# A deformable convolution and a mixture of experts in one kernel: last group cut in two, its sort and the tiles before it moved to earlier slots

## The edit

The last group of four supers (28 to 32) becomes two groups of two, each with 8 blocks of tokens and 12 tiles, 24 tiles in all where there were 20. The tiles of supers 20 to 24 are spaced 3.0 slots (3.55 before), those of 24 to 28 1.45 (2.2 before); the scatters of 20 to 24 go out in every slot (every second before), those of 24 to 28 did so already. The last super's second residual, norm, transposes, logits and top two run in slots 578 to 582 (580 to 590 before), its group's sort in 583 to 585 (591 to 595 before), and its scatters from 586 (596 before). The final gathers of supers 20 to 24 start at slot 567 at the earliest. By the schedule the program ends at slot 630 instead of 660.

```diff
-GROUPS = ((0, 4), (4, 8), (8, 12), (12, 16), (16, 20), (20, 24), (24, 28), (28, 32))
-STEPS = (3.55, 3.55, 3.55, 3.55, 3.55, 3.55, 2.2, 1.0)
-COMB_STEPS = (2, 2, 2, 2, 2, 1, 1, 1)
-SCATTERS = (24, 24, 24, 24, 24, 24, 24, 20)
-SCATTER_STEPS = (2, 2, 2, 2, 2, 2, 1, 0.5)
-SORT_IN = (0, 1, 0, 1, 0, 1, 0, 1)
+GROUPS = ((0, 4), (4, 8), (8, 12), (12, 16), (16, 20), (20, 24), (24, 28), (28, 30), (30, 32))
+STEPS = (3.55, 3.55, 3.55, 3.55, 3.55, 3.0, 1.45, 1.0, 1.0)
+COMB_STEPS = (2, 2, 2, 2, 2, 1, 1, 1, 1)
+COMB_FROM = (0, 0, 0, 0, 0, 567, 0, 0, 0)
+SCATTERS = (24, 24, 24, 24, 24, 24, 24, 24, 10)
+SCATTER_STEPS = (2, 2, 2, 2, 2, 1, 1, 1, 0.5)
+SORT_IN = (0, 1, 0, 1, 0, 1, 0, 1, 0)
...
+CLOSER = {SUM1: 2, POW: 3, NORM: 3, LOGIT: 6, TOP: 6}
+CLOSER_GROUP = {HOT: 7, COUNT: 7, TW: 8, STARTS: 8, PLACE: 8, POS: 9}
+CLOSER_TURN = 4
...
-        c = max(c + 1, int(x) + 13)
+        c = max(c + 1, int(x) + 13, COMB_FROM[g])
...
 def super_at(slot, step):
 
+    if slot == SLOTS + CLOSER.get(step, step):
+        return SUPERS - 1
     s, rest = divmod(slot - step - PAIRS, PAIRS)
-    return s if rest == 0 and 0 <= s < SUPERS else None
+    return s if rest == 0 and 0 <= s < SUPERS - 1 else None
+
+def turn_at(slot, k, later):
+
+    if slot == SLOTS + CLOSER_TURN + k:
+        return SUPERS - 1
+    s, rest = divmod(slot - TURN - 2 * k - later - PAIRS, PAIRS)
+    return s if rest == 0 and 0 <= s < SUPERS - 1 else None
...
 def group_at(slot, step):
 
-    return next((g for g in range(len(GROUPS)) if group_slot(g) + step == slot), None)
+    last = len(GROUPS) - 1
+    return next((g for g in range(last + 1) if group_slot(g) + (CLOSER_GROUP[step] if g == last else step) == slot), None)
...
-                    if (s := super_at(slot, TURN + 2 * k + 1)) is not None:
+                    if (s := turn_at(slot, k, 1)) is not None:
...
-                    if (s := super_at(slot, TURN + 2 * k)) is not None:
+                    if (s := turn_at(slot, k, 0)) is not None:
```

## The computation

```python
x = x + dcnv2(_ln_c(x), kernel, bias, offset_kernel, offset_bias)  # samples = xp[b, ys, xs]; bilinear sum; 3x3 conv
t = tokens(x); n = _ln_t(t)
rw, re = top_k(softmax(n @ router_w.T), 2); rw = rw / rw.sum(-1)
moe = n
for e in range(8):
    moe = moe + combine[:, e:e+1] * (gelu(n @ w1[e] + b1[e], approximate=False) @ w2[e] + b2[e])
out = t + moe
```

## The kernel as it stood

| | |
|---|---|
| median time, 3 runs | 2722.18 us (2716.98 to 2722.87) |
| profiled execution's own time | 2722.45 us |
| its span | 2720.6 us |
| TensorE (PE) busy | 2373.4 us, 87% |
| VectorE (DVE) busy | 1886.6 us, 69% |
| ScalarE (ACT) busy | 1565.0 us, 58% |
| GpSimd (POOL) busy | 1868.5 us, 69% |
| HBM traffic | 318 GB/s over the span |

### Its profile

How to read it: one execution, slowest core, us unless ns; L and a number is a source line. 1 busy time by engine, 2 the same in 40 slices (tenths; PEclk the granted TensorE clock), 3 DMA queues, 4 the chain that set the end, 5 groups by cost and what they waited for, 6 DMA issues and landing times. The chain is left out here.

```text
span 2720.6 us, 48441 instructions
## 1 busy us (share of the span) xinstructions
PE 2373.4 (87%) x14600; PEld 2117.6 (78%) x14600; DVE 1886.6 (69%) x5391; ACT 1565.0 (58%) x3763; POOL 1868.5 (69%) x1735
## 2 busy tenths in 40 slices
PE   6599999967998898989988998999988998899592
PEld 6589898956987787778877887888777877798482
DVE  2377979867876688768786778777866876675112
ACT  3355545533765576557665665666655664577383
POOL 1256656677767777777777777777777777774534
PEclk9799999988999999999999999999999999999896
DMA  7599999998989999999999999999999998996364
GB/s 225 170 401 394 389 396 380 318 338 296 349 304 328 341 363 333 320 334 363 338 335 327 369 339 335 334 364 339 344 329 331 358 340 298 317 365 206 129 184 130
DMA packets 367757, 867.48 MB, mean 319 GB/s; under 512 B 49032, under 2 KB 177288, under 8 KB 367248
## 3 DMA queue, kind: packets, MB, share of 16 engines
q0 software_dynamic: 190464, 671.20, 68.4%
q1 hardware_dynamic: 175776, 191.60, 20.8%
q10 hardware_dynamic: 1264, 1.59, 0.2%
HBM read 723.38 MB, written 140.85 MB: 318 GB/s over the span
## 5 line engine op out<-in xcount | busy, mean ns | idle before, releaser
L803 DVE SCALAR_TENSOR_TENSOR arena<-arena,plan_st 128x256 f32<-128x256 f32 x3456 | 1412.3, 478 | 435.0 <-ACT arena L519 431.9
L426 POOL DMA_INDIRECT arena<-corner_table,plan_st x1152 | 1261.5, 1095 | 459.4 <-issue 260.3
L874 PE MATMUL psum<-wc_sb,bt 128*128 128x256 f32 x4608 | 1140.8, 392 | 163.1 <-ACT bt L524 162.4
L874 PEld LDWEIGHTS psum<-wc_sb,bt 128*128 128x128 f32 x4608 | 859.6, 195 | 296.5 <-ACT bt L524 193.4
L519 ACT ACTIVATE arena<-arena,plan_st 128x256 f32<-128x256 f32 x1152 | 560.7, 506 | 654.8 <-DMA arena<-corner_table,plan_st 646.6
L958 PE MATMUL psum<-ident,arena 128*128 128x128 f32 x2304 | 354.8, 277 | 33.4 <-DVE arena L803 33.0
L958 PEld LDWEIGHTS psum<-ident,arena 128*128 128x128 f32 x2304 | 293.1, 144 | 103.5 <-DVE arena L803 45.2
L457 POOL DMA_INDIRECT yg<-ysort,pos x256 | 258.8, 1011 | 149.4 <-issue 71.5
L443 POOL DMA_INDIRECT usort<-arena,pos x256 | 275.2, 1075 | 109.5 <-issue 77.8
L524 ACT ACTIVATE bt<-psum 128x512 f32<-128x512 f32 x576 | 334.4, 581 | 18.8 <-PE psum L958 17.8
L918 PE MATMUL psum<-experts,tile_buf 128*128 x1280 | 322.6, 379 | 0.0
(11 more groups left out here) (102 smaller groups left out, 1418.9 us busy)
## 6 DMA issues: line engine op xcount, KB each, us to landing
xin<-usort SPq DMA_DIRECT2D x160, 256.0 KB, 6.5
ysort<-tile_buf SPq DMA_DIRECT2D x160, 256.0 KB
arena<-in_x SPq DMA_DIRECT2D x64, 512.0 KB, 10.5
corner_table<-arena SPq DMA_DIRECT2D x128, 256.0 KB, 6.9
arena<-corner_table,plan_st POOLq DMA_INDIRECT x1152, 7.1
out<-acc SPq DMA_DIRECT2D x128, 128.0 KB, 4.8
usort<-xin SPq DMA_DIRECT2D x40, 256.0 KB
experts<-in_wblk SPq DMA_DIRECT2D x1, 4108.0 KB, 16.5
```

What stands on the lines that cost most here:

```text
L426: pool.indirect_dma_start(ring[r], None, tables[s // BLOCKS], bass.IndirectOffsetOnAxis(ap=plan_st[:, v // HU, CORNERS, v % HU:v % HU + 1] ...
L803: dve.scalar_tensor_tensor(out=dst, in0=ring[(2 * slot + t) % RING][:, q * C:(q + 1) * C], scalar=plan_st[:, v // HU, q, v % HU:v % HU + 1 ...
L874: ins = pe.matmul(psum[:, h, t * C:(t + 1) * C], bt[:, q % 2, n:n + P], wc_sb[:, w:w + C], start=False, stop=k9 == TAPS - 1 and k == KC - ...
```

## On the chip

Change in run time: +2.0%.

The kernel became slower: 2777.09 us median (2771.18 to 2779.94, 4 runs) against 2721.18 us before, a ratio of 1.0205 with a 95% interval of [1.0184, 1.0226]. The profiled execution's span went from 2720.6 to 2769.3 us, 48.7 us more; it is the quickest of the four, so the trace shows 49 of the 56 us.

A forecast was written before the change was run, and what follows sets the result against it. GpSimd's issue of indirect transfers, then TensorE, limit slots 486 to 576, before a serial tail. Tail -82, moved tiles +40, scatters +8, final gathers +5: net -29 from 2722, 2693 us; predicted 2692, range 2668 to 2716.

The forecast's parts named there:

- The price of a tile: Last group's tiles in the tail: 4.6 us each, so 37 us less for 8 of its 20 tiles.
- The tail: After the convolution, some 235 us: loses 82 us in tiles, scatters, final gathers and sort chain; 5 us returns for gathers.
- The shorter sort chain: In the tail, the chain to the last group's sort gets shorter, saving 5 us.
- The 5 us for final gathers between the last scatters: In the tail, group 6's final gathers fall between the last scatters and add 5 us.
- The convolution's growth: Slots before 576: 13 more tiles add 40 us net, group 5's scatters in sixteen slots add 8 us.
- 40 us for moved tiles: Slots before 576 gain 13 tiles, 60 us of TensorE, some 20 us of it in idle time: +40 us.
- 8 for the scatters in every slot: Sixteen slots with group 5's scatters take 5.2 us instead of 4.0, the relief after only partly used: +8 us.
- the forecast's term of 20 us for tiles that fit into idle time: Before slot 576, some 20 of the 60 us of TensorE work for 13 added tiles fit where TensorE was idle.
- One reading: In the stretch from 2280 us, GpSimd's issue of indirect transfers, one per 1.3 us, is the limit.
- The rival that was named: Tiles at 1.45 slots cost 6.7 us, 87 us unhidden; sort stalls TensorE 15 us: about 2748 us; slower by over 0.2%: 0.08.

## Review

### Why the prediction was wrong

The prediction was 2692 us, 29 us faster; the kernel takes 2777.09 us, 56 us slower (49 us in the profiled execution). Two things went wrong, and each is shown by a run: 12 tiles that were placed where they take 10 us each instead of 4.6, and tiles that were moved into a stretch in which TensorE had no room.

**The main cause: tiles in adjacent slots that share one set of PSUM banks.** PSUM, the memory for TensorE's products, has eight banks in this kernel, and a tile uses three. The change places the 12 tiles of supers 28 to 30 in slots 575 to 586, one per slot, where all but the last still use the same three banks. There a tile takes 10 us, as both of its products wait until ScalarE has emptied a bank for TensorE, and ScalarE's next steps wait for these products. With these 12 tiles started at slot 586, where a second set of banks is free and the last sort is behind them, the kernel takes 42 us less (1.0052 [1.0031, 1.0072] of the kernel before, instead of 1.0205). With nothing changed but the second set, opened at slot 580 and so for seven of the 12 tiles, it takes 26 us less: that much is shown for the banks alone, and how the other 16 us divide between the banks and the place beside the sort is open. With the tiles of supers 24 to 28 at 2.0 slots, which puts the 12 tiles at slot 586 too and takes six tiles out of the convolution, it takes 2720.91 us, the time of the kernel before. And the kernel before, held to one set of banks, goes to 2839.64 us (one execution), 10.4 us for each of its last 20 tiles.

**The price of a tile was the step that failed.** The prediction took 4.6 us for every tile, from the last 20 tiles of the kernel before. For tiles in adjacent slots that price holds only with two sets of banks. It took for granted that the tiles of the first half would pass beside the sort of the second as the tiles there had done before; they ran at about 10 us each and held up the sort and the scatters, which stand in the same slots. The tail was forecast 77 us shorter (82 less the 5 for gathers between scatters); it is 202 instead of 231 us, 29 us shorter.

**The shorter sort chain was right, but not in this company.** Forecast at 5 us less. With the 12 tiles out of the way the first scatter follows the convolution's end after 26 us, where it was 42. Some 10 of these 16 us come from the absence of tiles and not from the sort's new slots, as the kernel before with the change's pacing alone, and so no tiles there, needs 32; the slots themselves give some 6. Among tiles of 10 us each it takes 59. The 5 us for final gathers between the last scatters came out: the 16 scatters take 25 us, where the first 16 of the last group took 20 before.

**The convolution's growth was right in kind and too small in size.** Forecast were 40 us for moved tiles and 8 for the scatters in every slot, 48 in all; measured, 78. With the scatters of supers 20 to 24 in every slot and nothing else changed, the kernel took 12 us more (1.0045 [1.0024, 1.0066]); in the changed kernel the lag is 17 us by slot 480. From slot 544 to the end of the convolution it needs some 60 us more. These are the same 31 slots in both kernels, before and after (PE, PEld, DVE, ACT, POOL, clock, DMA share, GB/s):

```profile
2365.00:2490.00 125.00, 125.00 (x799) 114.34 (x798) 87.56 (x247) 90.80 (x233) 85.51 (x76) 1.00 0.90 320
```

```profile
2383.00:2568.00 185.00, 167.67 (x1071) 152.24 (x1069) 94.63 (x268) 119.64 (x319) 89.46 (x89) 0.98 0.75 253
```

TensorE was full there before, so 43 us (167.67 - 125.00) are its own added work, with 272 more matmuls, about nine tiles of 30; the other 17 us are waits that weren't there. Nothing of this was hidden: the forecast's term of 20 us for tiles that fit into idle time is the second step that failed. It came from an idle share seen near 2300 us, but only some four tiles went there; the rest went where TensorE had no room. With the change's pacing alone, and the last group as before, the kernel takes 2783.07 us (1.0237 [1.02, 1.0273]): the convolution ends 54 us later and the tail gives nothing back, since its tiles had run beside the last sort and scatters while TensorE otherwise stood still. The sort alone got 10 us shorter there, and the final gathers between the scatters took 19.

**One reading held.** GpSimd's indirect transfers, one per 1.3 us, are as dense around 2300 us after the change (31 in 40 us), and so the spacing of 3.0 slots cost little between slots 486 and 544: some 6 us for four more tiles, 18 us at 4.6 each. The lag since slot 445 stays at 14 to 16 us from slot 480 to 544, where with the scatters alone it falls from 13 to 8.

**The rival that was named came near.** It said that dense tiles cost 6.7 us inside the convolution, none of it hidden, and that the sort stalls TensorE by 15 us, 2748 us (its own terms give 2693 + 47 + 15 = 2755). It had the direction, and its price came out in size: 60 us for nine more tiles in the last 31 slots, 6.6 each. It overlooked the 12 tiles behind them. Its evidence, six tiles in 40 us, came from tiles two slots apart and said nothing of adjacent ones. What the diff shows and the prediction didn't read is the rule that picks the banks: the slot from which every other tile changes sets was left at 586.

**What the split gives, and what stays open.** At the change's pacing the kernel takes 1.0237 of the time before without the split and 1.0052 with it (each against the kernel before on the same chip), when the 12 tiles start at slot 586: the split and the sort's new slots give some 50 us there. As the change places the 12 tiles (1.0205), 9 us are left of it, which is within the intervals. So the pacing cost what the split could have gained. With the tiles of supers 24 to 28 at 2.0 slots both together come to 1.0007 [0.9994, 1.0021]: a shorter end (39 us from the last tile's first product to the last final gather, 47 before) stands against a convolution that ends 29 us later. The split at the old pacing wasn't tried. Nor was the overlap that it was made for: in both runs all 24 tiles of the last two groups stand in a row from slot 586 on, and no run has all 12 tiles beside the sort with two sets of banks.

### What to carry to other kernels

A price per tile belongs to the buffers it was measured with: before moving pipelined work to denser slots, look which slots let neighbours use different PSUM banks, and move the point at which the second set opens together with the work. Work that runs in a hole beside a serial chain can be nearly free (12 tiles held up the sort here by some 10 us, not by 55); moved ahead into a stretch in which TensorE is busy all the time, it costs its full time (54 us here) and may shorten nothing. Indirect transfers from one engine are a budget per slot: of 13 us that bunching them cost here, the emptier slots behind gave 5 back.

### What the runs showed that was not expected

Slots in which TensorE waits can cost twice, as its granted clock is lower in parts of them. From 2600 to 2640 us the kernel before has a granted clock of 1.00, and the changed kernel 0.87. With the change's pacing alone TensorE stands still for 77 of the 80 us from 2560 us, and its granted clock there is 0.50. The busy share alone doesn't order them: the changed kernel has 0.96 from 2560 to 2600 us with 23.27 us of work, and 0.87 in the next 40 us with 25.01. Within the tail of the changed kernel the same four matmuls took 1.03 us and 1.91 us:

```profile
2579.74 1.03 PE L934 MATMUL psum<-experts,tile_buf 128*128 x4
...
2589.02 1.91 PE L934 MATMUL psum<-experts,tile_buf 128*128 x4
```

In between TensorE had stood still for 2.94 us on a copy of ScalarE. The ratio of the two durations is 1.85, near that of the clock's two levels, 2.4 and 1.2 GHz. The Trainium skill, "TensorE: Matmul & The Clock Gate", section "Part 1: The HAM clock gate (the "warmup" mystery)", says that the slow level is the default and that activity releases it; by that rule, the trace agrees: the kernel whose tiles wait longer runs part of them at the lower level. The kernel before, held to one set of banks, shows it more strongly: 16 first products take 3.62 us in places and 2.04 in others, and its clock is 0.83 from 2680 to 2720 us. That is probably why one set of banks cost 120 us and not the 98 that turns of 9.5 us instead of 4.6 give; it was not isolated.
